# Third tile's rows transposed into the second probabilities' place, and third exponentials ahead of the second probabilities

### Which function is being tuned?

```python
q_r = einsum('bshq,hqr->bhsr', q_big, W_qr); k_r = einsum('bld,hdr->bhlr', kv_rope, W_kr)
scores = einsum('bhsr,bhlr->bhsl', q_r, k_r)          # 16 heads, 64 keys
attn = softmax(scores, axis=-1)
ctx_c = einsum('bhsl,bld->bhsd', attn, kv_rope)       # then w_kc_kv and Wo
x = x + tanh(g_xattn) * xattn(layernorm(x), ctx)
x = x + tanh(g_ffn) * ffn(layernorm(x))               # silu(gate) * up, then down
```

### What was edited?

The third tile's rows (tile 2) are transposed into a place of their own, `third_xt`, which lies in the second half of `pt`. The transpose no longer waits for the first tile's scores, but for the last matmul of v; in return the transpose of the second tile's probabilities, which overwrites that place, waits for the third tile's scores. The second tile's row sums go to a PSUM bank of their own, and the fourth tile's scores wait for the second tile's shifted scores instead of its row inverses. On ScalarE the third tile's exponentials are moved ahead of the fifth tile's rows and the second tile's probabilities. On GpSimd the normalised probabilities of the second tile are moved ahead of the second part of the fifth tile's rows.

```diff
--- before.py
+++ after.py
@@ -158,6 +158,7 @@
 
         u_t = work[:, 4096:8192]
         pt = work[:, 4096:6144].bitcast(FP16).rearrange("p (i s q t) -> p i s q t", i=2, s=2, q=PAIRS)
+        third_xt = work[:, 5120:5632].bitcast(FP16).rearrange("p (s c t) -> p s c t", s=2, c=DCH)
         xn = [work[:, 6144 + i * D:6144 + (i + 1) * D] for i in range(2)]
         xt = work[:, 7168:8192].bitcast(FP16).rearrange("p (i s c t) -> p i s c t", i=2, s=2, c=DCH)
         xn_both = work[:, 6144:7168]
@@ -273,6 +274,7 @@
             return psum[:, (i % 2) * HL:(i % 2 + 1) * HL]
 
         warm_ps = psum[:, 2048:2560]
+        second_sum = psum[:, 2560:2560 + H]
         row_sum = psum[:, 0:2 * HL].rearrange("p (m n) -> p m n", m=2)[:, :, 0:H]
 
         def last_pt_ps(s):
@@ -547,16 +549,20 @@
 
                 m = n % 2
                 sp.wait_ge(x_lo_ready, n + 1)
-                if n >= 2:
+                if n == 2:
+                    sp.wait_ge(v_filled, 2 * PAIRS)
+                elif n >= 2:
                     sp.wait_ge(scores_ready, n - 1)
-                dst = xt[:, m].rearrange("p s c t -> p (s c) t")
-                sp.dma_start_transpose(dst, x_rows[m]).then_inc(xt_loaded[m], 16)
+                dst = third_xt if n == 2 else xt[:, m]
+                sp.dma_start_transpose(dst.rearrange("p s c t -> p (s c) t"), x_rows[m]).then_inc(xt_loaded[m], 16)
 
             def transpose_probabilities(t):
 
                 m = t % 2
                 sp.wait_ge(p_lo_ready, t + 1)
-                if t >= 2:
+                if t == 1:
+                    sp.wait_ge(scores_ready, 3)
+                elif t >= 2:
                     sp.wait_ge(attn_ready, t - 1)
                 sp.dma_start_transpose(pt[:, m].rearrange("p s q t -> p (s q) t"), p_rows[m]).then_inc(pt_loaded[m], 16)
 
@@ -709,12 +715,15 @@
                 nc.gpsimd.tensor_tensor(p_rows[m][:, HL:2 * HL], ex[m], p_rows[m][:, 0:HL], ALU.subtract) \
                     .then_inc(p_lo_ready, 1)
 
-            def probabilities(i, m):
+            def normalised_probabilities(i, m):
 
                 pool.wait_ge(row_inv_ready, i + 1)
                 nc.gpsimd.tensor_tensor(by_head(ex[m]), by_head(ex[m]),
                                         row_inv[:, m, :].unsqueeze(2).to_broadcast([P, H, L]), ALU.mult) \
                     .then_inc(probs_ready, 1)
+
+            def probabilities(i, m):
+                normalised_probabilities(i, m)
                 weight_sums_while_cast(i)
                 second_part_of_probabilities(i, m)
 
@@ -777,9 +786,14 @@
                     normalisation(X, TPB, TPB)
                 elif t == 11:
                     normalisation(X1, 0, DUO)
+                if t == 1:
+                    normalised_probabilities(1, 1)
                 if t + LAG < NT:
                     second_part_of_rows(t + LAG, (t + LAG) % 2)
-                probabilities(t, t % 2)
+                if t == 1:
+                    second_part_of_probabilities(1, 1)
+                else:
+                    probabilities(t, t % 2)
                 if t == 4:
                     normalisation(X, 2 * TPB, TPB)
                 elif t == 8:
@@ -992,7 +1006,10 @@
             act.wait_ge(exp_scale_ready, 1)
             act.wait_ge(pool_constants, 1)
             for i in range(NT):
-                exponentials(i)
+                if i != 2:
+                    exponentials(i)
+                if i == 1:
+                    exponentials(2)
                 if i + LAG < NT:
                     later_rows(i + LAG)
                 for n in PIECES_OF_PERIOD.get(i, ()):
@@ -1256,14 +1273,15 @@
                 if i == 0:
                     return
                 m = i % 2
+                sums = second_sum if i == 1 else row_sum[:, m, :]
                 dve.wait_ge(exp_ready, i + 1)
-                nc.vector.tensor_reduce(row_sum[:, m, :], by_head(ex[m]), AX.X, ALU.add) \
+                nc.vector.tensor_reduce(sums, by_head(ex[m]), AX.X, ALU.add) \
                     .then_inc(row_sum_ready, 1)
                 dve.wait_ge(row_sum_ready, i + 1)
-                nc.vector.tensor_scalar(row_sum[:, m, :], row_sum[:, m, :], 1.0 / P_SCALE, None, ALU.mult) \
+                nc.vector.tensor_scalar(sums, sums, 1.0 / P_SCALE, None, ALU.mult) \
                     .then_inc(row_scaled, 1)
                 dve.wait_ge(row_scaled, i + 1)
-                nc.vector.reciprocal(row_inv[:, m, :], row_sum[:, m, :]).then_inc(row_inv_ready, 1)
+                nc.vector.reciprocal(row_inv[:, m, :], sums).then_inc(row_inv_ready, 1)
 
             def residual(t):
 
@@ -1575,8 +1593,11 @@
 
                 m = k % 2
                 pair_loaded(xt_loaded, i, m)
-                if not isinstance(i, int) or i >= 2:
+                if isinstance(i, int) and i == 3:
+                    pe.wait_ge(shifted_ready, 2)
+                elif not isinstance(i, int) or i >= 2:
                     pe.wait_ge(row_inv_ready, i - 1)
+                x_t = third_xt if isinstance(i, int) and i == 2 else xt[:, m]
                 if isinstance(i, int) and i == 0:
 
                     pe.wait_ge(g_lo_ready, H - 2)
@@ -1587,7 +1608,7 @@
                         for c in range(DCH):
                             for sx, sy in ((0, 0), (0, 1), (1, 0)):
                                 last = nc.tensor.matmul(scores_ps(k)[:, n * 512:(n + 1) * 512],
-                                                        xt[:, m, sx, c, :], g_at(sy, c, b, n),
+                                                        x_t[:, sx, c, :], g_at(sy, c, b, n),
                                                         start=c == 0 and sx + sy == 0,
                                                         stop=c == DCH - 1 and sx == 1)
                 else:
```

### What did one profiled run look like?

How to read it: one execution, slowest core, us unless ns; L and a number is a source line. 1 busy time by engine, 2 the same in 40 slices (tenths; PEclk the granted TensorE clock), 3 DMA queues, 4 the chain that set the end, 5 groups by cost and what they waited for, 6 DMA issues and landing times.

```text
span 474.3 us, 6495 instructions
## 1 busy us (share of the span) xinstructions
PE 459.7 (97%) x2218; PEld 224.5 (47%) x2218; DVE 332.1 (70%) x506; ACT 263.4 (56%) x352; POOL 253.5 (53%) x276
## 2 busy tenths in 40 slices
PE   8969999999999999999999999999999999999997
PEld 4715278634444444444444444444444444444444
DVE  1656889773789877888988877777553777776223
ACT  2575976743447544458764566666760676675000
POOL 0000002246776556977998389977543577776000
PEclk9989999999999999999999999999999999999999
DMA  7995022573658796666779000000597000000111
GB/s 261 422 367 244 0 82 97 145 210 67 129 119 171 162 216 140 151 155 140 148 149 132 14 0 2 0 1 1 129 172 167 23 0 1 1 1 1 66 46 66
DMA packets 88480, 52.17 MB, mean 110 GB/s; under 512 B 80128, under 2 KB 80640, under 8 KB 87040
## 3 DMA queue, kind: packets, MB, share of 16 engines
q1 hardware_dynamic: 88160, 51.61, 42.6%
q10 hardware_dynamic: 288, 0.16, 0.1%
HBM read 28.16 MB, written 4.19 MB: 68 GB/s over the span
## 4 chain that ended last, share of the span: by engine, by line
PE 78%; ACT 7%; DMA 6%; POOL 3%; DVE 2%; issue 2%; SPq 1%; ACTq 0%; DVEq 0%; POOLq 0%
PE psum L1647 28%; PE psum L1676 16%; PE psum L1627 14%; PE psum L1597 13%; PE psum L1559 4%; DMA v_region<-in_wo 4%; ACT g_region L859 2%; DMA v_region<-x_rows 2%; PE psum L1509 2%; ACT v_region L881 1%; ACT g_region L919 1%; ACT work L903 1%; ACT x_parts L914 1%; POOL x_rows L727 1%; PE psum L1589 1%
## 5 line engine op out<-in xcount | busy, mean ns | idle before, releaser
L1647 PE MATMUL psum<-v_region,g_region 128*128 128x512 f16 x544 | 123.3, 379 | 0.7 <-DMA v_region<-x_rows 0.7
L1627 PE MATMUL psum<-v_region,work 128*128 (+1 forms) x384 | 85.3, 379 | 0.4 <-DVE x_res L1272 0.4
L1647 PEld LDWEIGHTS psum<-v_region,g_region 128*128 128x128 f16 x544 | 53.1, 98 | 65.1 <-issue 1.1
L1597 PE MATMUL psum<-g_region,work 128*128 (+1 forms) x360 | 80.2, 379 | 2.7 <-DVE row_inv L1266 1.5
L1627 PEld LDWEIGHTS psum<-v_region,work 128*128 128x128 f16 x384 | 37.5, 98 | 45.3 <-issue 0.5
L1597 PEld LDWEIGHTS psum<-g_region,work 128*128 128x128 f16 x360 | 35.1, 98 | 45.8 <-issue 2.5
L1676 PE MATMUL psum<-g_region,v_region 128*128 128x512 f16 (+1 forms) x246 | 56.2, 360 | 0.0
L709 POOL TENSOR_TENSOR spare<-work,spare 128x1024 f16<-128x1024 f32 x16 | 34.1, 2131 | 16.2 <-ACT spare L933 16.1
L1428 DVE TENSOR_TENSOR psum<-psum,down_row 128x512 f32<-128x512 f32 x15 | 10.5, 700 | 41.2 <-PE psum L1676 41.2
L830 POOL TENSOR_TENSOR work<-work 128x512 f32<-128x512 f32 x22 | 28.0, 1274 | 15.9 <-ACT work L1035 10.2
L1676 PEld LDWEIGHTS psum<-g_region,v_region 128*128 128x128 f16 x246 | 24.1, 98 | 24.5
(11 more groups left out here) (155 smaller groups left out, 784.4 us busy)
## 6 DMA issues: line engine op xcount, KB each, us to landing
work<-in_wffn SPq DMA_DIRECT2D x15, 512.0 KB, 4.5
x_res<-in_wq SPq DMA_DIRECT2D x4, 1024.0 KB, 14.7
out<-spare SPq DMA_DIRECT2D x15, 256.0 KB, 2.0
g_region<-in_wkcq SPq DMA_DIRECT2D x4, 768.0 KB, 16.2
v_region<-in_wo SPq DMA_DIRECT2D x3, 1024.0 KB, 15.9
x_res<-in_x SPq DMA_DIRECT2D x3, 1024.0 KB, 5.3
g_region<-in_wqr SPq DMA_DIRECT2D x4, 384.0 KB, 14.2
g_region<-in_wkckv SPq DMA_DIRECT2D x1, 1024.0 KB, 7.8
```

Of the source, the lines that this page charges most:

```text
L1597: last = nc.tensor.matmul(scores_ps(k)[:, n * 512:(n + 1) * 512], xt[:, m, sx, c, :], g_at(sy, c, b, n), start=c == 0 and sx + sy == 0, st ...
L1627: last = nc.tensor.matmul(out_ps(k), pt[:, m, sx, q, :], v_at(q, sy, b), start=q == 0 and sx + sy == 0, stop=q == PAIRS - 1 and sx == 1)
L1647: last = nc.tensor.matmul(ps, blocks(w, c), operand(o, sx, c), start=begin and c == 0 and (sx, w) == terms[0], stop=end and c == 1 and (sx ...
```

### How fast was the old version?

| | |
|---|---|
| time, median of 3 runs | 475.85 us (475.36 to 476.34) |
| time of the profiled execution | 476.09 us |
| its span, first to last instruction | 474.3 us |
| TensorE busy | 459.7 us (97%) |
| VectorE / ScalarE / GpSimd busy | 332.1 / 263.4 / 253.5 us |
| chain of waits, 0.7 to 119.7 us | DMA, all engines in turn |
| chain of waits, 119.85 to 249.53 us | TensorE only: scores L1597 and attention products L1627 in turn, 5.18 us each |
| chain of waits, 249.53 to 261.99 us | transposes and splits of the rows for the feed-forward part |
| chain of waits, 261.99 us to the end | TensorE (L1647, L1676), then 0.86 us of VectorE |

### Did it help?

About level: a run takes 0.4% less time than it did.

The changed kernel takes 473.53 us (median of 11 runs, 471.59 to 473.88) where the kernel before took 475.36 us in the same comparison (473.96 to 476.69): a ratio of 0.996, 95% interval 0.9942 to 0.9979. The profiled execution took 473.79 us with a span of 472.0 us, against 476.09 and 474.3 us.

The account below looks back on a forecast made before the run. It took a ring through all engines to bound the start of attention. Removed waits, less the fifth tile's transpose delay, start the fifth scores 1.6 to 2.0 us earlier, passed on one for one: 474.0 us, range 473.2 to 475.2 us.

Parts of the forecast that it names:

- two of three stops of TensorE: Start of attention: of idle times 1.15, 0.73 and 0.79 us before the third, fourth and fifth scores, the last two end.
- The fourth scores' wait falls away, the fifth's too: TensorE, start of attention: waits for the second and third tiles' row inverses vanish, saving 0.73 us and 0.79 us.
- The earlier third transpose may save up to 1.15 us, or nothing: Before the third scores: earlier issue saves up to 1.15 us, but sharing queues with loads of x may prevent earlier landing.
- The earliest end of the first attention product, 117.3 us: TensorE, start of attention: the first attention product was to end between 117.3 and 118.3 us.
- The exponential ahead of the fifth tile's rows delays their transpose by some 0.75 us: ScalarE: fifth tile's transpose issues near 114.7 us, lands at 117.8 us; fifth scores start at about 117.9 or 118.3 us.
- The feared landing time of 6.2 us: Strongest opposing case: delayed fifth-tile transpose needs 6.2 us, fifth scores start at 121 us, kernel takes 477.0 us.
- A start moved earlier moves the end one for one: From 119.85 to 249.53 us the chain holds only back-to-back matmuls, so an earlier start moves the end equally.
- Later tiles have slack: After the fifth scores: second probabilities land before the second attention product wants them, near 123 us.

### Why was the prediction right, and where two of its steps were off?

The forecast was 474.0 us, faster, by ending two of three stops of TensorE at the start of attention. Measured were 473.53 us against 475.36 us, a ratio of 0.996 (0.9942 to 0.9979).

The main cause is that two stops of TensorE, 0.73 us of idle time before the fourth tile's scores and 0.79 us before the fifth's, are gone, and that it takes both halves of the change to end them. The fourth scores stopped because the second tile's row sums lay in the PSUM half that they write; the fifth because the third tile's exponentials stood on ScalarE behind other work until 116.80 us, although their input was ready at 110.74 us. With the row sums in a bank of their own and nothing else, the kernel took 475.12 us beside 475.15 us before (ratio 0.9992, 0.9972 to 1.0013): the stop moved to the fifth scores, whose idle time grew to 1.97 us. With the new order of ScalarE and GpSimd and nothing else, it took 474.24 us (0.9977, 0.9955 to 0.9998), and the fifth scores started 0.96 us earlier. With both, but the third tile's rows in their old place, it took 473.46 us (0.9964, 0.9940 to 0.9988), with the fifth scores 1.96 us earlier: the whole gain. Earlier is meant here and below in the distance from the second half of the first tile's scores, as that start itself differs between traces. The ScalarE part and the GpSimd part of the new order were not tried apart. It stays open which of them is needed. Estimates from the rows: with the ScalarE part alone, the second tile's probabilities would be issued for their transpose at about 119.0 us and landed 4.4 us later, 1.0 us after TensorE begins to multiply them (122.39 us). With the GpSimd part alone, the third exponentials would start at about 114.1 us instead of 116.80 us and the row inverses be there at about 117.0 us, which may be early enough.

Point by point:

- *The fourth scores' wait falls away, the fifth's too.* Both did. The term was sized at 0.73 + 0.79 = 1.52 us by the idle times, and was too small. In the trace before, two blocks of 24 matmuls that follow without a stop are 5.18 us apart, but the third and fourth scores 6.09 us (108.54 - 102.45), and the first attention product and the fifth scores 6.13 us (119.85 - 113.72). So the two stops cost 0.91 and 0.95 us, 1.86 us in all, and the fifth scores started 1.83 us earlier. The difference lies in how the profile draws a block: its line is 5.34 us long though the next block can start 5.18 us after it, so 0.16 us of a stop hide under the end of the line, and the idle time begins only behind it.
- *The earlier third transpose may save up to 1.15 us, or nothing, as it shares the queue with the loads of x.* It saved nothing: the third scores started 9.11 us behind the second half of the first tile's scores instead of 9.09 us. Issued at 91.5 us instead of 96.2 us, the transpose landed after 10.1 instead of 6.2 us, 0.9 us behind the second weight piece. With it moved ahead of the two loads of x and the two weight pieces, it landed after 3.1 us and the stop was gone, so the loads ahead of it were what held it. The earliest end of the first attention product, 117.3 us, which counted on that gain, is also 0.1 us too late by its own terms (119.06 - 0.73 - 1.15 = 117.18). The Trainium skill, "DMA: Bandwidth & Descriptors", section "Queues, rings and completion order", says that each DMA engine takes the descriptors of one queue in ring order; these three landings (10.1, 6.2 and 3.1 us) agree. The same page's advice, in "Rules for kernel authors", to issue a DMA early and wait on it late brought nothing here, where the issue came 4.7 us earlier and the third scores 0.02 us later.
- *The exponential ahead of the fifth tile's rows delays their transpose by some 0.75 us, and it lands at the edge of the need.* The delay was 0.62 us: the transpose went out at 20.61 us before (113.97 - 93.36) and at 21.23 us after (113.78 - 92.55), counted from the second half of the first tile's scores. It landed after 3.0 us, at 116.8 us, 0.4 us ahead of the fifth scores. So it was no longer hidden by much: with the third tile's transpose moved ahead of the loads, and the third scores earlier by it, the fifth scores idled 1.11 us for exactly this transpose and started only 0.07 us earlier than in the changed kernel. The feared landing time of 6.2 us did not occur; the last load ahead of this transpose was issued at 90.77 us and had landed at 100.7 us.
- *A start moved earlier moves the end one for one.* Not fully in the traces. TensorE's matmuls ran without a stop up to 246.88 us, but from there to the feed-forward part it took 12.80 us instead of 12.46 us, so 1.50 of 1.83 us were left. TensorE waited 0.98 us instead of 0.68 us for the last transposed rows. From the fifth scores to the feed-forward part it is 142.14 us before and 141.96 us with the row sums' bank alone, where TensorE did not wait for these rows at all, but 142.35 to 142.55 us in all four kernels with the new order, where it waited 0.90 to 1.06 us. No run was made to find out why these rows land later against TensorE's work, and it stays open. This step, too large by 0.33 us, and the stops, sized too small by about as much, cancelled by luck. The forecast lay 1.85 us under its starting point of 475.85 us, and so also held a part of the third transpose's gain, which did not come; that the two medians are 1.83 us apart is luck in part too, as at equal clock the kernels are some 1.56 us apart (last section).
- *Later tiles have slack.* They had: in the changed kernel TensorE does not stop between 101.66 and 246.88 us.

The profile overstates the change: 0.81 us of the 2.3 us between the two spans lie in front of everything that was changed, and 1.50 us are what reached the feed-forward part.

### What carries over to other kernels?

Where two engines wait for each other in a ring, look for the wait behind the one that is removed: ending the first stop alone gave nothing, ending the second alone gave half. Size a stop of TensorE by the distance of the blocks on both sides of it, not by the idle time alone, which here left out 0.16 to 0.18 us of each. Before a transfer is given a buffer of its own so that it can go out earlier, see what lies ahead of it in its queue; here only one line of issue order, moved as well, brought it in time. And ask what waits next: that kernel's next stop, 1.11 us long, took nearly all of the gain.

### What was not expected of the hardware?

The times of one and the same kernel come in steps that go with the mean granted clock of TensorE. Of the 35 runs of the kernel before, the 7 at a mean clock of 0.999 or 1.000 took 473.28 us in the median, the 23 at 0.995 or 0.996 took 475.17 us, and the 5 at 0.993 took 476.87 us, so a step is as large as the whole change. At a clock of 0.995 or 0.996 in both, the changed kernel took 473.61 us (10 runs, of the first comparison), 1.56 us less than those 475.17 us, which fits the 1.50 us of the traces. The medians of the experiments at this clock bear out the account: 475.29 us with the bank alone (9 runs), 474.27 us with the order alone (8), 473.57 us with both and the old place (7). With the third transpose ahead of the loads it is 473.17 us (7 runs), 0.4 us less than with the old place, which the traces do not show (the feed-forward part starts at +167.14 us there and at +167.13 us in the changed kernel). Where the clock was lost, the stages of the kernel after show (the columns of interest: stretch, its length, PE busy, and PEclk, the granted clock, in the last but two):

```profile
core 0: us, PE busy (x) PEld busy (x) DVE busy (x) ACT busy (x) POOL busy (x), PEclk, DMA share, GB/s
...
24.00:30.00 6.00, 4.38 (x22) 1.21 (x18) 1.37 (x8) 4.25 (x7) 0.35 (x1) 1.00 1.02 409
30.00:33.00 3.00, 0.44 (x2) 0.25 (x4) 2.09 (x4) 3.00 (x4) 0.00 (x0) 0.94 0.75 250
33.00:36.00 3.00, 3.00 (x10) 0.76 (x8) 3.00 (x3) 1.12 (x2) 0.00 (x0) 0.50 1.00 415
36.00:39.00 3.00, 3.00 (x16) 1.03 (x14) 1.36 (x2) 2.16 (x2) 0.00 (x0) 0.99 1.01 426
```

From 33 to 36 us the granted clock is 0.50, the level of 1.2 GHz, and 10 matmuls are done where the next 3 us at 2.4 GHz do 16. Just before, TensorE had stood idle, as its line on the timeline says:

```profile
32.56 7.07 PE L1527 MATMUL psum<-v_region,work 128*64 128x512 f32 x24 [4.17 <-DVE v_region L1160]
```

The profiled executions all have this stretch; that the runs at a clock of 1.000 go without it is inferred from their mean clock, as none of them left a trace.
